# All engines' orders rewritten in an eight-core macaron block, with the gates' scales in two parts and the idle matmuls in four

### Which function is being tuned?

```python
x = x + 0.5 * ffn(layernorm(x), Wq, routers, leaf_values, Wout_w, Wout_b)
x = x + recurrence(layernorm(x), Wa, Wx, ba, bx, Lam)
x = x + 0.5 * ffn(layernorm(x), Wq, routers, leaf_values, Wout_w, Wout_b)

def ffn(x):                      # 8 x 2048 x 512; a soft tree of depth 8, 255 nodes, 256 leaves
    gate = sigmoid((x @ Wq.T) @ routers.T)
    leaf_prob = leaf_probs(gate)             # product of the branch probabilities of each path
    return (leaf_prob @ leaf_values) @ Wout_w.T + Wout_b

def recurrence(x):
    r, i = sigmoid(x @ Wa + ba), sigmoid(x @ Wx + bx)
    at = sigmoid(Lam) * exp(-r * log(8.0))
    bt = sqrt(1 - at * at) * (i * x)
    return associative_scan(over time, y[t] = at[t] * y[t - 1] + bt[t])
```

### What was edited?

The item of the gates' peaks becomes two items of TensorE's list, "peaks" and "spread", the second without a bank of its own. The 19 idle matmuls after the first logits become four items of 5, "warm", each in a bank taken in turn. With these the banks of all later items move. The lists of TensorE, ScalarE, VectorE, GpSimd and of the transfer queue are written in a new order; the work in them is the same. The diff is cut to the parts around the beginning and the end; the stretches left out hold reorderings alone.

```diff
@@ -57,7 +57,7 @@
     ROOT = 2.0 ** 7
     HIDDEN_SCALE = ROOT * 2.0 ** (DEPTH - 1)
     TOP = 14
-    WARM_UP, KEEP_WARM = 5, 19
+    WARM_UP, KEEP_WARM = 5, 5
     EXPONENT = 0x7F800000
 
     ROOT_SCALE = (0.5 / XN) ** 2
@@ -66,33 +66,33 @@
-    ORDER = [("logits1", 0, 0), ("leaves1", 0, 0), ("leaves1", 0, 1), ("ffn1", 0, 0), ("ffn1", 0, 1), ("peaks", 0),
-             ("rows1", 1, 0), ("rows1", 1, 1), ("rows1", 1, 2), ("rows1", 1, 3), ("logits1", 1, 0), ("logits1", 1, 1),
-             ("rows2", 0, 0), ("rows2", 0, 1), ("rows2", 0, 2), ("rows2", 0, 3), ("pair", 0), ("r", 0, 1),
...
-             ("logits3", 1, 1), ("i", 3, 2), ("i", 3, 3), ("leaves3", 1, 0), ("leaves3", 1, 1), ("pair", 4),
-             ("i", 4, 0), ("i", 4, 1), ("ffn3", 1, 0), ("r", 4, 2), ("i", 4, 2), ("r", 4, 3), ("ffn3", 1, 1),
-             ("i", 4, 3), ("y", 3, 0), ("y", 3, 1), ("y", 3, 2), ("ffn3", 1, 2), ("y", 3, 3), ("logits3", 2, 0),
-             ("logits3", 2, 1), ("ffn3", 1, 3), ("leaves3", 2, 0), ("leaves3", 2, 1), ("ffn3", 2, 0), ("rows3", 3, 0),
-             ("rows3", 3, 1), ("ffn3", 2, 1), ("rows3", 3, 2), ("y", 4, 0), ("y", 4, 1), ("rows3", 3, 3),
-             ("ffn3", 2, 2), ("logits3", 3, 0), ("logits3", 3, 1), ("rows3", 4, 0), ("ffn3", 2, 3), ("rows3", 4, 1),
-             ("rows3", 4, 2), ("leaves3", 3, 0), ("rows3", 4, 3), ("leaves3", 3, 1), ("logits3", 4, 0),
-             ("ffn3", 3, 0), ("ffn3", 3, 1), ("ffn3", 3, 2), ("leaves3", 4, 0), ("leaves3", 4, 1), ("ffn3", 3, 3),
-             ("ffn3", 4, 0), ("ffn3", 4, 1)]
+    ORDER = [("logits1", 0, 0), ("warm", 0), ("leaves1", 0, 0), ("warm", 3), ("leaves1", 0, 1), ("ffn1", 0, 0),
+             ("ffn1", 0, 1), ("warm", 1), ("peaks", 0), ("warm", 2), ("rows1", 1, 0), ("rows1", 1, 1), ("spread", 0),
+             ("rows1", 1, 2), ("rows1", 1, 3), ("logits1", 1, 0), ("logits1", 1, 1), ("rows2", 0, 0), ("rows2", 0, 1),
+             ("rows2", 0, 2), ("rows2", 0, 3), ("pair", 0), ("r", 0, 1), ("leaves1", 1, 0), ("leaves1", 1, 1),
+             ("ffn1", 1, 0), ("ffn1", 1, 1), ("ffn1", 1, 2), ("ffn1", 1, 3), ("rows1", 2, 0), ("rows1", 2, 1),
...
+             ("i", 3, 3), ("ffn3", 0, 1), ("pair", 4), ("i", 4, 0), ("r", 4, 2), ("i", 4, 1), ("leaves3", 1, 0),
+             ("leaves3", 1, 1), ("r", 4, 3), ("i", 4, 2), ("y", 3, 0), ("y", 3, 1), ("y", 3, 2), ("ffn3", 1, 0),
+             ("y", 3, 3), ("ffn3", 1, 1), ("logits3", 2, 0), ("logits3", 2, 1), ("i", 4, 3), ("ffn3", 1, 2),
+             ("ffn3", 1, 3), ("leaves3", 2, 0), ("leaves3", 2, 1), ("ffn3", 2, 0), ("rows3", 3, 0), ("rows3", 3, 1),
+             ("ffn3", 2, 1), ("rows3", 3, 2), ("rows3", 3, 3), ("y", 4, 0), ("y", 4, 1), ("ffn3", 2, 2),
+             ("logits3", 3, 0), ("logits3", 3, 1), ("rows3", 4, 0), ("ffn3", 2, 3), ("rows3", 4, 1), ("rows3", 4, 2),
+             ("rows3", 4, 3), ("leaves3", 3, 0), ("leaves3", 3, 1), ("logits3", 4, 0), ("ffn3", 3, 0), ("ffn3", 3, 1),
+             ("ffn3", 3, 2), ("leaves3", 4, 0), ("leaves3", 4, 1), ("ffn3", 3, 3), ("ffn3", 4, 0), ("ffn3", 4, 1)]
 
     BANKS, taken = {}, 0
     for what, g, *part in ORDER:
-        for n in range(2 if what == "pair" else 1):
+        for n in range({"pair": 2, "spread": 0}.get(what, 1)):
             key = {"pair": ("ri" if g < LAST else "rr")[n]}.get(what, what)
             BANKS.setdefault((key, g), []).append(taken % 8)
             taken += 1
@@ -1298,11 +1300,16 @@
 
 
             pe.wait_ge(constants, 3)
-            def keep_busy(count):
+            def keep_busy(count, bank):
                 for _ in range(count):
-                    nc.tensor.matmul(psum[:, SCRATCH_BANK, 0:P], ident[:, :], ident[:, :], start=True, stop=True)
-
-            keep_busy(WARM_UP)
+                    nc.tensor.matmul(psum[:, bank, 0:P], ident[:, :], ident[:, :], start=True, stop=True)
+
+            keep_busy(WARM_UP, SCRATCH_BANK)
+
+            def idle(i):
+                bank = BANKS["warm", i][0]
+                take(bank)
+                keep_busy(KEEP_WARM, bank)
 
             def w1_products():
                 pe.wait_ge(loaded_routers, 16)
@@ -1338,6 +1345,8 @@
 
             def gate_peaks(g):
                 peak_rows(GATES_READY, GATE_COLS)
+
+            def gate_spread(g):
                 spread_scales(GATES_READY, GATE_COLS)
 
             def w2_products(j, chunks):
@@ -1521,10 +1530,10 @@
             w2_products(0, (2, 3))
             w2_products(1, range(KD))
             first_logits()
-            keep_busy(KEEP_WARM)
             work = {"logits1": logits1_pair, "logits3": logits3_pair, "leaves1": leaves1_half, "leaves3": leaves3_half,
                     "ffn1": ffn1_tile, "ffn3": ffn3_tile, "pair": first_pair, "r": r_chunk, "i": i_chunk, "y": y,
-                    "rows1": rows1_chunk, "rows2": rows2_chunk, "rows3": rows3_chunk, "peaks": gate_peaks}
+                    "rows1": rows1_chunk, "rows2": rows2_chunk, "rows3": rows3_chunk, "peaks": gate_peaks,
+                    "spread": gate_spread, "warm": idle}
             for what, g, *part in ORDER[1:]:
                 work[what](g, *part)
 
@@ -1055,226 +1056,227 @@
             w1_lo()
+            for t in range(3):
+                row_stats(1, 1, t)
             combine_w2(0)
-            for t in range(4):
-                row_stats(1, 1, t)
             combine_w2(1)
-            row_stats(1, 2, 0)
+            row_stats(1, 1, 3)
             w2_scale()
             tree_1(0)
             row_moments(1, 1)
+            w2_lo()
+            row_stats(1, 2, 0)
+            leaves1_lo(0)
             row_stats(1, 2, 1)
             row_stats(1, 2, 2)
-            w2_lo()
-            leaves1_lo(0)
             add_ffn1(0, 0)
+            row_stats(1, 2, 3)
+            add_ffn1(0, 1)
             row_stats(2, 0, 0)
-            add_ffn1(0, 1)
             row_stats(2, 0, 1)
+            row_moments(2, 0)
             gate_scales()
-            row_stats(1, 2, 3)
-            row_moments(2, 0)
+            rows1_lo(1)
+            gate_weights_lo(0)
+            row_stats(1, 3, 0)
+            row_stats(1, 3, 1)
             row_moments(1, 2)
-            rows1_lo(1)
-            for t in range(4):
-                row_stats(1, 3, t)
...
             scale_input(3, 0)
             scale_input(3, 1)
             scan(3, 0)
-            scan(3, 1)
             scale_input(3, 2)
+            scale_input(3, 3)
+            for c in range(1, 4):
+                scan(3, c)
             gate_input(4, 0)
-            scale_input(3, 3)
-            scan(3, 2)
-            scan(3, 3)
-            finish(1, 0)
-            gate_input(4, 1)
-            finish(1, 1)
+            leaves3_lo(1)
             for t in range(3):
                 add_recurrence(3, t)
-            for t in range(3):
+            row_stats(3, 3, 0)
+            add_recurrence(3, 3)
+            for t in range(1, 4):
                 row_stats(3, 3, t)
-            add_recurrence(3, 3)
+            finish(1, 0)
+            row_moments(3, 3)
             carry_on(3)
+            finish(1, 1)
+            gate_input(4, 1)
+            scale_input(4, 0)
             gate_input(4, 2)
+            scale_input(4, 1)
+            scan(4, 0)
+            scan(4, 1)
+            tree_3(2)
             gate_input(4, 3)
-            scale_input(4, 0)
-            row_stats(3, 3, 3)
-            scale_input(4, 1)
             scale_input(4, 2)
-            row_moments(3, 3)
-            finish(1, 2)
-            tree_3(2)
-            scan(4, 0)
+            scale_input(4, 3)
             leaves3_lo(2)
-            scan(4, 1)
-            scale_input(4, 3)
             scan(4, 2)
             scan(4, 3)
+            finish(1, 2)
             finish(1, 3)
             finish(2, 0)
             add_recurrence(4, 0)
             row_stats(3, 4, 0)
             add_recurrence(4, 1)
+            row_stats(3, 4, 1)
             finish(2, 1)
-            row_stats(3, 4, 1)
+            carry_on(4)
             finish(2, 2)
-            carry_on(4)
             row_moments(3, 4)
             tree_3(3)
             finish(2, 3)
             leaves3_lo(3)
             tree_3(4)
-            finish(3, 0)
-            finish(3, 1)
+            for t in range(3):
+                finish(3, t)
             leaves3_lo(4)
-            finish(3, 2)
             finish(3, 3)
             finish(4, 0)
             finish(4, 1)
@@ -621,171 +619,174 @@
...
             roots(3)
+            r_gate(4, 0)
             i_gate(4, 0)
-            r_gate(4, 0)
             r_gate(4, 1)
+            r_decay(4, 0)
             i_gate(4, 1)
-            r_decay(4, 0)
-            r_decay(4, 1)
             r_square(4, 0)
             r_gate(4, 2)
+            r_rest(4, 0)
+            r_decay(4, 1)
+            r_gate(4, 3)
+            leaves3_hi(1)
+            r_decay(4, 2)
+            columns_hi(3, 2)
             r_square(4, 1)
-            r_rest(4, 0)
+            r_square(4, 2)
             r_rest(4, 1)
+            r_decay(4, 3)
```

(325 more changed lines are left out.)

16 lines of the change are left out of this document (removed), and 21 rows, old and new, of the table ORDER.

### What does the profiler show before the change?

The page is one execution under the profiler, slowest core; times in us unless marked ns, Lnnn a source line. Parts: engine busy times, 40 slices in busy tenths (PEclk is TensorE's granted clock), DMA queues, the critical chain, the costliest instruction groups (busy, mean ns, idle before and its releaser), DMA issues. The chain is left out here.

```text
span 269.6 us, 3980 instructions; the slowest of 8 cores (245.2 to 269.6 us)
## 1 busy us (share of the span) xinstructions
PE 248.9 (92%) x1366; PEld 154.8 (57%) x1366; DVE 194.8 (72%) x476; ACT 168.3 (62%) x275; POOL 94.6 (35%) x127
## 2 busy tenths in 40 slices
PE   4499986999999999999999999999999999598895
PEld 4383574873886444844444665444675788366652
DVE  2117788988878973663895787899097799893675
ACT  6003254976567739659854577997197999784520
POOL 1060046672240647024626032579013124243300
PEclk9999998888888888888888888888888899999799
DMA  7999800000024510150021142421300602022106
GB/s 124 294 315 359 298 15 0 2 0 1 2 41 115 122 38 0 20 138 0 12 66 32 50 76 81 74 84 30 125 2 0 149 10 79 0 80 78 64 17 233
DMA packets 11205, 21.75 MB, mean 81 GB/s; under 512 B 1073, under 2 KB 3121, under 8 KB 10930
## 3 DMA queue, kind: packets, MB, share of 16 engines
q1 hardware_dynamic: 11040, 21.50, 28.7%
q10 hardware_dynamic: 146, 0.01, 0.0%
HBM read 9.44 MB, written 4.19 MB: 51 GB/s over the span
## 5 line engine op out<-in xcount | busy, mean ns | idle before, releaser
L828 DVE BATCH_NORM_STATS2 stats<-resid 128x6 f32<-128x512 f32 x48 | 31.1, 677 | 8.6 <-DMA resid<-in_x 8.5
L532 ACT ACTIVATE norm<-resid,shift,rstd 128x512 f32<-128x512 f32 x32 | 28.2, 929 | 4.6 <-POOL shift L357 4.6
L347 POOL TENSOR_SCALAR var_eps<-moments 128x4 f32<-128x4 f32 (+1 forms) x15 | 4.1, 274 | 76.4 <-DVE moments L833 76.1
L474 ACT ACTIVATE tanh_r<-psum,columns_s,scales 128x512 f32<-128x512 f32 (+1 forms) x20 | 13.6, 687 | 27.4 <-PE psum L1374 27.2
L384 POOL TENSOR_TENSOR n2l<-cols,n2h 128x512 f16<-128x512 f32 (+1 forms) x20 | 19.1, 986 | 30.6 <-ACT n2h L540 27.4
L1368 PE MATMUL psum<-n2h,wxh 128*128 128x512 f16 (+1 forms) x80 | 29.5, 381 | 0.0
L1368 PE MATMUL psum<-n2h,wxl 128*128 128x512 f16 (+1 forms) x80 | 29.5, 381 | 0.0
L1368 PE MATMUL psum<-n2h,wah 128*128 128x512 f16 (+1 forms) x80 | 29.0, 380 | 0.3 <-ACT n2h L468 0.3
L1368 PE MATMUL psum<-n2h,wal 128*128 128x512 f16 (+1 forms) x80 | 29.1, 381 | 0.0
L384 POOL TENSOR_TENSOR n3l<-norm,n3h 128x512 f16<-128x512 f32 (+1 forms) x12 | 16.8, 1433 | 18.3 <-ACT n3h L540 18.3
L846 DVE TENSOR_TENSOR resid<-psum,resid 128x512 f32<-128x512 f32 x16 | 10.6, 681 | 16.9 <-PE psum L1473 16.9
(11 more groups left out here) (148 smaller groups left out, 600.4 us busy)
## 6 DMA issues: line engine op xcount, KB each, us to landing
out_x<-resid SPq DMA_DIRECT2D x7, 512.0 KB, 3.0
resid<-in_x SPq DMA_DIRECT2D x3, 1024.0 KB, 17.2
cols<-squares_b SPq DMA_DIRECT2D x12, 256.0 KB, 4.7
norm<-squares SPq DMA_DIRECT2D x12, 256.0 KB, 4.6
norm<-in_w_q SPq DMA_DIRECT2D x2, 512.0 KB, 9.7
resid<-in_x SPq DMA_DIRECT2D x2, 512.0 KB, 14.3
norm<-in_w_out SPq DMA_DIRECT2D x2, 512.0 KB, 12.1
state<-in_w_x SPq DMA_DIRECT2D x1, 1024.0 KB, 19.0
```

The lines of the kernel that those rows point to most:

```text
L474: nc.scalar.activation(tanh_r[c % 2][:, tokens(g)], psum[:, gate_bank(g, c, 0), tokens(g)], ACT.Tanh, bias=ba_half[:, c:c + 1], scale=act_ ...
L532: nc.scalar.activation(to, of, ACT.Identity, bias=shift[n][:, at:at + 1], scale=rstd[n][:, at:at + 1]).then_inc(normed[n], 1)
L828: nc.vector.bn_stats(stats[n][:, at, :], resid[:, at, :]).then_inc(stat[n], 1)
```

### What were the times without the change?

| | before |
|---|---|
| time, median of 3 runs | 272.59 us (271.43 to 272.73) |
| the profiled execution | 271.4 us, span 269.6 us on the slowest core |
| spans of the cores | 245.2 to 269.6 us |
| TensorE busy | 248.9 us (92%) |
| VectorE busy | 194.8 us (72%) |
| ScalarE busy | 168.3 us (62%) |
| GpSimd busy | 94.6 us (35%) |
| mean granted TensorE clock, core 4 | 0.876 |
| mean granted TensorE clock, core 2 (245.2 us) | 0.986 |

### What happened to the run time?

New time over old: 0.892, so faster.

The changed kernel takes 242.52 us (median of 4 runs, 241.26 to 244.72), against 272.66 us of the kernel before, which ran beside it (4 runs, 271.43 to 283.12). The ratio is 0.892, with a 95% interval of 0.880 to 0.904: 30.1 us faster, far outside the predicted range of 266.0 to 273.6 us.

What follows compares the result with a forecast made beforehand. The prediction took TensorE, busy at clock 0.81 from about 56 to 214 us, as the bound, with only its waits at beginning and end to gain: 1.5 + 1.1 = 2.6 us, from 272.59 to 270.0 us, range 266.0 to 273.6.

Steps and rivals of the forecast that it cites:

- only the beginning and the end, where TensorE waits, can give time back: From about 56 to 214 us TensorE has no idle time at clock 0.81; a new order can't shorten that stretch.
- faster: Whole kernel: faster by over 0.5%, chance 0.55; forecast 270.0 us from 272.59.
- The beginning, 1.5 us forecast: Wait for gates' scales: 1.0 us of transposes moved in, 1.1 us of clock, less about 0.6 us: 1.5 us.
- The end, 1.1 us forecast: Waits for group 2's leaves and group 4's normalised rows: VectorE's new order gains 1.1 of 4.44 us.
- its chain: End, group 4's rows: the chain from recurrence through statistics, scales and normalising stays; wait before 1.96 us.
- The way to slower: Before the first leaves: TensorE idles about 3.3 us, clock falls; new orders add end waits; about 274.5 us, slower chance 0.21.

### Why was the prediction wrong?

**The main cause.** The change fills the idle stretch of TensorE around the gates' peaks and scales with idle matmuls. In the kernel before, the granted clock falls to 0.50 (1.2 GHz) behind that stretch; 4.5 to 7 us after the clock is back at 1.00 (2.4 GHz), some pairs of cores go to 0.81 and stay there for about 160 us, through the dense part of the kernel. With nine idle matmuls put into the wait and nothing else changed, the kernel before took 248.7 instead of 272.3 us. With the two idle items of five taken out of the changed kernel and everything else left, it took 267.0 us. Counted over all executions with recorded clocks, one or more pairs of cores had a mean clock below 0.89 in 26 of 27 where the wait was empty (15 of the kernel before, 4 with the new orders alone, 7 of 8 with the two items out) and in 3 of 16 where it was filled. The filled wait is so worth 21.5 to 23.5 of the 30.1 us measured. That it moves the time by way of the clock is shown; how the empty wait brings on the 0.81 is not.

The sequence on core 4 of the kernel before, in windows of 1 us: hardly any work, 0.50, back at 1.00, 0.81 from about 55 us, and 1.00 again from about 215 us.

```profile
44.00:45.00 1.00, 0.34 (x3) 0.32 (x3) 0.54 (x6) 0.00 (x0) 0.00 (x0) 1.00 0.00 0
46.00:47.00 1.00, 1.00 (x7) 1.00 (x6) 0.84 (x5) 0.85 (x2) 0.75 (x3) 0.50 0.00 0
...
49.00:50.00 1.00, 1.00 (x11) 0.89 (x10) 1.00 (x2) 1.00 (x3) 0.45 (x2) 1.00 0.00 0
...
54.00:55.00 1.00, 0.73 (x8) 0.53 (x7) 0.96 (x8) 1.00 (x4) 0.00 (x0) 0.97 0.00 0
55.00:56.00 1.00, 1.00 (x8) 0.70 (x9) 0.96 (x4) 1.00 (x5) 0.74 (x2) 0.81 0.00 0
214.00:215.00 1.00, 1.00 (x6) 0.38 (x5) 1.00 (x3) 0.99 (x2) 0.00 (x0) 0.81 0.79 258
215.00:216.00 1.00, 1.00 (x10) 0.77 (x9) 1.00 (x2) 1.00 (x3) 0.00 (x0) 0.96 0.66 188
```

**The step that failed: "only the beginning and the end, where TensorE waits, can give time back".** The prediction saw TensorE busy at 0.81 from 56 to 214 us (20.00 of 20 us in most windows, 19.7 in two) and took the clock as a property of that stretch, which no order could change. So its sum had no term for a rise of that clock. The clock was set by what stood ahead of the stretch, at the very place where the change acts. The trace of before had the sign: in the same execution cores 2 and 3 fell to 0.50 like the others but had no 0.81, and they ended after 245.2 and 246.6 us instead of 266.7 to 269.6. The window from 120 to 140 us, 0.81 on core 4, reads on core 2 of before:

```profile
120.00:140.00 20.00, 19.16 (x107) 10.44 (x106) 19.65 (x42) 13.94 (x21) 7.76 (x10) 1.00 0.23 54
```

The forecast of "faster" came out, but not by its sum: 2.6 us of shorter waits were forecast, and most of the 30.1 us measured is the clock.

**How much is the clock, how much the orders.** The idle items and the scales in two parts, with every other order as before, took 249.4 us against 270.9 of before: 21.5 us. The new orders with the old idle matmuls took 268.4 us, a ratio of 0.992 whose interval holds 1. Both together took 242.5 us, about 7 us less than the idle items with the old orders (measured in another set, with 272.7 for before). The slowest core hides part of what the orders do, so the cores are compared at like clocks. At a mean clock of 0.87 to 0.88 they took 263.8 to 267.9 us with the new orders alone (median of 22 spans 264.8) and 266.0 to 271.0 before (28 spans, 268.7); above 0.97 they took 238.8 to 243.7 (10 spans, 241.8) and 243.1 to 248.5 (28 spans, 246.3). So the orders alone took some 4 us from a core at either clock, and with the wait filled the median core gains 6.9 us by them (246.2 to 239.3).

**The beginning, 1.5 us forecast.** The mechanism held: idle matmuls and eight transposes took the place of the 1.81 us wait for the scales, and the sixteen transposes take 2.18 instead of 3.17 us. From the first idle matmul behind the first logits to the first transposes of the recurrence's rows it is 20.56 us before (33.12 to 53.68 on core 4) and 19.61 us after (31.98 to 51.59 on core 6); over all cores it is 20.55 to 20.96 and 19.59 to 19.65. That is about 0.95 us of the 1.5 forecast, so the term was too large. What the step missed is what the restored clock does later.

**The end, 1.1 us forecast.** The term was too small, as far as cores at full clock show it. On core 2 of the kernel before a second fall to 0.50, from 212 to 215 us, stands behind the two waits for the leaves of group 2. Its timeline and a window:

```profile
209.35 1.36 PE L1427 MATMUL psum<-ident,leaf 128*128 128x128 f32 x8 [2.48 <-DVE leaf L873]
211.48 0.38 PE L1368 MATMUL psum<-w2h,leaf3h 128*128 128x512 f16 x1 [0.78 <-ACT leaf3h L468]
```

```profile
200.00:215.00 15.00, 11.63 (x77) 8.12 (x75) 13.72 (x40) 11.67 (x15) 2.91 (x6) 0.89 0.07 26
```

Core 0 of the changed kernel, the same window:

```profile
200.00:215.00 15.00, 14.76 (x99) 9.50 (x97) 13.72 (x35) 11.75 (x18) 5.95 (x6) 1.00 0.18 67
```

That is 3.13 us more of TensorE's busy time and a clock of 1.00 for 0.89, an estimate of 4.8 us (3.13 + 0.11 x 15) of the 6.7 us between these two cores (245.2 and 238.5 us). The busy time is the orders' doing: the idle items with the old orders leave it at 11.58 to 12.29 us in this window, the changed kernel has 14.74 to 14.78, on all eight cores. The clock is so only in part: with the old orders and nine idle matmuls in the wait, three of eight cores had no second fall, and in the changed kernel cores 4 to 6 fall to 0.50 at about 221 us, behind the wait of 1.96 us for the rows of group 4. That wait stayed, as forecast for its chain.

**The way to slower.** It had the idle stretch ahead of the first leaves and a fall of the clock there. The wait there is 1.62 us in the changed kernel, and no core's clock fell behind it in the profiled execution. With the scales spread ahead of the transposes again, the clock did fall behind the same wait on two cores, and five idle matmuls took 2.34 instead of 1.28 us. That costs at least 1 us on such a core, and no 0.81 followed.

### What carries over to other kernels?

Read the granted clock of every core, not of the slowest alone: where cores of one execution do the same work at different clocks, the clock is part of what a change can move, and the core at full clock shows about the time to be had (245.2 us before; 248.7 us with the wait filled). Where a lowered clock follows an idle stretch of TensorE ahead of a long dense one, fill that stretch; nine idle matmuls in one wait were worth 23.5 us here, all the new orders alone some 4 us on a core. And do the rest of the tuning on a core at full clock, because a lowered clock hides waits: from 100 to 200 us of the kernel before, TensorE has no idle time on core 4, at 0.81, and 1.6 us of it on core 2, at 1.00.

### What did the hardware show that was not expected?

- The 0.81 comes to pairs of cores (0 and 1, 2 and 3, 4 and 5, 6 and 7), to one pair or to several, and holds for about 160 us: from 54.9 to 215.2 us on core 4 of the kernel before, from about 54 to 214 us on core 2 of the changed kernel without the two idle items. It ends while TensorE is still busy without a gap (1.00 of 1 us on either side of 215 us on core 4). The Trainium skill, "TensorE: Matmul & The Clock Gate", section "Seeing it yourself", has a peak-current limiter at 13/16 of the clock, which agrees with the 0.81; it says that three cores of a die with dense matmuls set it off, that the whole die is taken and that the lower clock stays as long as the load. There these traces differ and decide: pairs, about 160 us, and eight cores with 20.00 of 20 us busy at 1.00 in the changed kernel. That the 0.81 here is this limiter is not shown.
- In the traces of this case the fall to 0.50 comes behind an idle stretch (core 2 of the changed kernel without the two idle items: 0.39 us busy in the 2 us from 42 us on, 0.50 from 46 us on). The Trainium skill, "TensorE: Matmul & The Clock Gate", section "What's actually happening", says that 1.2 GHz is the array's state after idling and that activity brings back 2.4 GHz; the traces agree.
- The fall alone is not enough. All eight cores had it in the profiled execution of the kernel before, and three pairs went to 0.81; all eight had it in the changed kernel without the two idle items, and one pair went. The falls near 212 us on cores at full clock were not followed by 0.81 in the 30 us that were left. Whether the idle stretch or the return of the clock sets it off, and why 0.81 still came in 3 of 16 executions with the wait filled, stays open: no trace shows those three. Open too are two executions near 280 us, with mean clocks of 0.81 to 0.84 on four cores.
